# Layer 0's attention in rounds of four steps, with the maxima turned at round ends

### What is the reference?

```python
# layer 0: B, C, H, W = 8, 512, 32, 32; heads = 8; d = 64; N = 1024
xf = (x * cw[:, :, None, None]).reshape(B, C, N).transpose(0, 2, 1)
Q, K, V = (heads_split(xf @ W.T + b) for W, b in ((Wq, bq), (Wk, bk), (Wv, bv)))
scores = jnp.einsum('bhnd,bhmd->bhnm', Q, K) / d ** 0.5
bias = (1.0 - mf[:, :, :, None] * mf[:, :, None, :]) * NEG
w = jax.nn.softmax(scores + bias, axis=-1)
attn = jnp.einsum('bhnm,bhmd->bhnd', w, V).transpose(0, 2, 1, 3).reshape(B, N, C)
attn = attn @ Wo.T + bo
y = xf + attn
mu, var = y.mean(axis=-1, keepdims=True), y.var(axis=-1, keepdims=True)
y = (y - mu) * jax.lax.rsqrt(var + LN_EPS) * gamma + beta
# layer 1: projections of y, a second attention, a two-matrix MLP with mish, plus y
```

### What does the change do?

The steps now go in 16 rounds of four. `FLOW` lists for each round the order of TensorE's work ahead of the weighings: "S" a step's scores, "s" a search, "T" a turn of maxima in the middle of a round, a tuple a projection, and "in" that a search goes inside it. The four weighings of a round follow at its end, then the closing work. Four of the turns of maxima become closing work and are made in the bank `T10` of the scores; the second step of the next round waits until they are split. The square of the inverse deviation, the normals of the first half, their residuals, the output sums and the quarters of weights are given new places and in part another engine; of the normals only the first chunk stays in the bank `S0`, and the others are written over `y`. The arithmetic is the same. The diff is shown without the queue of SyncE, whose stores and loads follow the new rounds.

```diff
@@ -86,32 +86,47 @@
-ROUNDS = STEPS // 2
-EARLY = {19: ("wo", 0, 1)}
-LATE = {0: ("q", 2, 0), 1: ("k", 3, 0), 2: ("k", 3, 1), 3: ("q", 3, 0), 4: ("q", 3, 1), 7: ("q", 2, 1), 8: ("q", 1, 1),
-        11: ("q", 0, 1), 18: ("wo", 0, 0), 19: ("wo", 0, 2), 20: ("wo", 0, 3)}
-CLOSING = {**{4 * i + 4: ("z", i) for i in range(UNITS - 1)}, **{4 * i + 2: ("mx", i + 1) for i in range(UNITS - 1)}}
-MEAN_ROUND, VARIANCE_ROUND = 22, 26
-SUM_ROUNDS = [c for c, w in CLOSING.items() if w[0] == 'z']
-
-
-SEARCHES = {c: [] for c in range(ROUNDS)}
-for _r, _c in enumerate((0, 0, 1, 1, 1, 2, 2, 2)):
-    SEARCHES[_c].append((1, _r))
-for _i in range(2, UNITS):
-    for _r in range(2 * QT):
-        SEARCHES[4 * _i - 5 + _r // 2].append((_i, _r))
-
-
-
-
-PLACES = {c: ("between", "last") if c % 4 == 3 else ("ahead", "last") for c in range(ROUNDS) if SEARCHES[c]}
-PLACES[1], PLACES[2] = ("between", "inside", "last"), ("ahead", "behind", "last")
+
+ROUNDS = STEPS // 4
+PLAIN = ("s", "S", "S", "s", "S", "S", "s")
+FLOW = [
+    (("q", 2, 0), *PLAIN, "in", ("k", 3, 0), "s"),
+    ("s", "S", "S", "s", "in", ("k", 3, 1), "T", "S", "S", "s", "in", ("q", 3, 0), "s"),
+    (*PLAIN, "in", ("q", 3, 1), "s"),
+    PLAIN,
+    ("s", "S", "S", "s", "in", ("q", 2, 1), "S", "S", "s", ("q", 1, 1), "s"),
+    PLAIN,
+    (*PLAIN, "in", ("q", 0, 1), "s"),
+    PLAIN,
+    PLAIN,
+    ("s", "S", "S", "s", "S", "S", "T", "in", ("wo", 0, 0), "s"),
+    ("in", ("wo", 0, 1), "S", "S", "s", "in", ("wo", 0, 2), "S", "S", "s", "in", ("wo", 0, 3), "s"),
+    PLAIN,
+    PLAIN,
+    ("s", "S", "S", "s", "S", "S", "T"),
+    ("S", "S", "S", "S"),
+    ("S", "S", "S", "S"),
+]
+TURNS_INSIDE = {1: 1, 9: 5, 13: 7}
+CLOSING = {c: (("z", c // 2 - 1),) for c in range(2, ROUNDS, 2)}
+for _c, _i in ((2, 2), (4, 3), (6, 4), (10, 6)):
+    CLOSING[_c] += (("mx", _i),)
+CLOSING[11], CLOSING[13] = (("lm", 0),), (("lv", 0),)
+
+
+SEARCHES = [(i, r) for i in range(1, UNITS) for r in range(2 * QT)]
+SEARCHED = [sum(flow.count("s") + flow.count("in") for flow in FLOW[:c]) for c in range(ROUNDS + 1)]
+assert SEARCHED[-1] == len(SEARCHES)
 def closing(c):
-    return [w for w in (CLOSING.get(c), {MEAN_ROUND: ("lm", 0), VARIANCE_ROUND: ("lv", 0)}.get(c)) if w]
+    return CLOSING.get(c, ())
+
+
+def works(c):
+
+    return [("mx", TURNS_INSIDE[c]) if item == "T" else item for item in FLOW[c] if item == "T" or isinstance(item, tuple)]
 JOIN = [("z", 7), ("wo", 1, 0), ("wo", 1, 1), ("wo", 1, 2), ("wo", 1, 3), ("qk1", 0, 0), ("qk1", 1, 0), ("lm", 1),
@@ -127,10 +142,9 @@
         WORK.append(("mx", 0))
         BANK["mx", 0] = "S0"
 for _c in range(ROUNDS):
-    for _w in (EARLY.get(_c), LATE.get(_c), *closing(_c)):
-        if _w:
-            WORK.append(_w)
-            BANK[_w] = {"mx": "S0", "lv": "S1"}.get(_w[0], "F")
+    for _w in (*works(_c), *closing(_c)):
+        WORK.append(_w)
+        BANK[_w] = {"mx": "T10" if _w in closing(_c) else "S0", "lv": "S1"}.get(_w[0], "F")
 _n = 0
 for _w in JOIN:
     WORK.append(_w)
@@ -156,8 +170,8 @@
 QUARTERS = [(which, c) for which in ("wo", "wqk1", "wv1") for c in range(CC)]
-HIGHS = {14: (0, 1), 15: (2, 3), 18: (4, 5), 22: (6, 7), 26: (8, 9), 27: (10, 11)}
-LOWS = {15: (0, 1), 16: (2, 3), 19: (4, 5), 23: (6, 7)}
+HIGHS = {7: (0, 1, 2, 3), 9: (4, 5, 6, 7), 12: (8, 9), 13: (10, 11)}
+LOWS = {8: (0, 1), 9: (2, 3), 12: (4, 5)}
 DVE_ADDS = [s for s in range(STEPS) if s % NT in ((4, 5, 6, 7) if s // NT == UNITS - 1 else (7,))]
@@ -363,7 +377,7 @@
     def normed(g, o):
-        return yt[:, o, :] if g else bank["S0"]
+        return yt[:, o, :] if g or o else bank["S0"]
     def wqk_part(u, which, part):
         return wqk[u // 2][:, u % 2, which, part, :]
...
@@ -643,6 +663,8 @@
                         pe.wait_ge(al_ok, g * PAIRS + n + 1)
                     mm = product(dst, ((wo_part(0, o, c), ah[:, c, :]), (wo_part(0, o, c), al[:, c, :]),
                                        (wo_part(1, o, c), ah[:, c, :])), n == 0, n == CC - 1)
+                    if after and n < CC - 1:
+                        after(n)
                 if CC - 1 in chunks:
                     mm.then_inc(work_ps, 1)
...
@@ -708,8 +730,8 @@
                     pe.wait_ge(*added(work[1] * NT + NT - 1))
                     if work[1] == UNITS - 1:
-                        pe.wait_ge(x1h_ok, CC)
-                        pe.wait_ge(x1l_ok, CC)
+                        pe.wait_ge(x1h_ok, 1)
+                        pe.wait_ge(x1l_ok, 1)
                     for j in range(2):
                         mm = pe.matmul(dst[D * j:D * j + D, :], ones[:], zacc[work[1] % 2][:, j, :], start=True, stop=True)
                 elif kind == "mx":
@@ -777,7 +799,12 @@
                     pe.wait_ge(mx_in, 32 * (i + 1))
                 if s == 1:
                     for b in ("T10", "T11"):
-                        wait_evicted(last_in(b, NUMBER[LATE[0]]))
+                        wait_evicted(last_in(b, NUMBER[FLOW[0][0]]))
+
+                if s % 4 == 1:
+                    for work in closing(s // 4 - 1):
+                        if work[0] == "mx":
+                            wait_evicted(work)
                 wait(pe, exp_ok, s - 1)
                 for j in range(2):
...
@@ -819,28 +846,26 @@
                 if work == TURN_AFTER:
                     do(("mx", 0))
             for c in range(ROUNDS):
-                def search_at(place):
-                    for (unit, r), at_place in zip(SEARCHES[c], PLACES.get(c, ())):
-                        if at_place == place:
-                            search(unit, r)
-
-                if c in EARLY:
-                    do(EARLY[c])
-                search_at("ahead")
-                scores(2 * c)
-                search_at("between")
-                scores(2 * c + 1)
-                search_at("behind")
-                if c in LATE:
-                    do(LATE[c], after=lambda n: search_at("inside") if n == 1 else None)
-                search_at("last")
-                if c:
-                    weigh(2 * c - 2)
-                    weigh(2 * c - 1)
+                searches, steps = iter(SEARCHES[SEARCHED[c]:SEARCHED[c + 1]]), iter(range(4 * c, 4 * c + 4))
+                inside = False
+                for item in FLOW[c]:
+                    if item == "S":
+                        scores(next(steps))
+                    elif item == "s":
+                        search(*next(searches))
+                    elif item == "T":
+                        do(("mx", TURNS_INSIDE[c]))
+                    elif item == "in":
+                        inside = True
+                    elif inside:
+                        do(item, after=lambda n: search(*next(searches)) if n == 1 else None)
+                        inside = False
+                    else:
+                        do(item)
+                for s in range(4 * c, 4 * c + 4):
+                    weigh(s)
                 for work in closing(c):
                     do(work)
-            weigh(STEPS - 2)
-            weigh(STEPS - 1)
@@ -1010,8 +1035,9 @@
                     act.activation(rs[:], src, ACT.Ln, bias=eps[:]).then_inc(rl_ok, 1)
                     act.wait_ge(rl_ok, g + 1)
                     act.activation(rs[:], rs[:], ACT.Exp, scale=-0.5).then_inc(re_ok, 1)
-                    act.wait_ge(re_ok, g + 1)
-                    act.activation(sq[0][:], rs[:], ACT.Square).then_inc(r2_ok, 1)
+                    if g:
+                        act.wait_ge(re_ok, g + 1)
+                        act.activation(sq[0][:], rs[:], ACT.Square).then_inc(r2_ok, 1)
             def exps(s):
@@ -1083,27 +1109,39 @@
                     for which in (1, 0):
                         split_wqk(2 + work[1] // 2, which)
             for c in range(ROUNDS):
-                i, r = c // 4, c % 4
-                if c == 29:
-                    exps(2 * c)
+                i, second = c // 2, c % 2
                 for work in closing(c - 1):
-                    if work[0] in ("z", "lv"):
+                    if work[0] == "z" and c < 14:
                         evict(work)
-                if c != 29:
-                    exps(2 * c)
-                exps(2 * c + 1)
-                if LATE.get(c) in QK0:
-                    evict(LATE[c])
-                if r == 0 and i:
-                    keep_heads(i - 1)
-                if r == 1 and i:
-                    heads_high(i - 1)
+                steps = iter(range(4 * c, 4 * c + 4))
+                for item in FLOW[c]:
+                    if item == "S":
+                        s = next(steps)
+                        exps(s)
+                        if s == 53:
+                            square(0, 3)
+                        if s % 4 == 1 and second and 0 < i < UNITS - 1:
+                            heads_high(i - 1)
+                        if s == 49:
+                            square(0, 0)
+                            square(0, 1)
+                        if s == 57:
```

(200 more changed lines are left out.)

1 line of the change is left out of this document (removed).

### What does the profiler show before the change?

The page is one execution under the profiler, slowest core; times in us unless marked ns, Lnnn a source line. Parts: engine busy times, 40 slices in busy tenths (PEclk is TensorE's granted clock), DMA queues, the critical chain, the costliest instruction groups (busy, mean ns, idle before and its releaser), DMA issues.

```text
span 472.3 us, 5653 instructions; the slowest of 8 cores (468.7 to 472.3 us)
## 1 busy us (share of the span) xinstructions
PE 447.9 (95%) x2016; PEld 275.0 (58%) x2016; DVE 302.1 (64%) x392; ACT 235.2 (50%) x349; POOL 209.8 (44%) x167
## 2 busy tenths in 40 slices
PE   2599999999999999999999999998999999999997
PEld 2478877665655546655544487886333333338885
DVE  2697656547565766566866767837887878853222
ACT  2664234335353656135677515314778787865500
POOL 9343406435456699648896220000444434257000
PEclk9999999999999999999999999999999999999999
DMA  7832207347221541180302002777752520000022
GB/s 197 275 70 34 51 15 168 124 117 179 66 91 47 156 93 66 34 172 1 122 7 61 1 0 112 172 180 227 202 129 51 117 62 2 0 1 0 0 90 89
DMA packets 18346, 42.28 MB, mean 90 GB/s; under 512 B 2872, under 2 KB 3256, under 8 KB 17542
## 3 DMA queue, kind: packets, MB, share of 16 engines
q1 hardware_dynamic: 18318, 41.92, 33.5%
HBM read 28.01 MB, written 11.67 MB: 84 GB/s over the span
## 4 chain that ended last, share of the span: by engine, by line
PE 81%; DVE 6%; DMA 5%; issue 3%; ACT 3%; SPq 1%; POOL 1%; ACTq 0%; DVEq 0%; POOLq 0%
PE ps_t L624 15%; PE ps_of L624 14%; PE ps_of L889 12%; PE ps_of L801 10%; PE ps_s L767 7%; PE ps_t L785 5%; PE ps_t L786 5%; PE ps_t L874 5%; PE ps_s L874 2%; DMA x_raw<-in_x 2%; PE ps_s L624 2%; DVE x_low L1351 1%; DMA ks<-queries_keys 1%; PE ps_of L714 1%; DVE max_minus L1295 1%
## 5 line engine op out<-in xcount | busy, mean ns | idle before, releaser
L1295 DVE TENSOR_REDUCE max_minus<-ps_s 128x1 f32<-128x1024 f32 x64 | 78.2, 1222 | 54.3 <-PE ps_s L767 54.3
L1629 POOL TENSOR_TENSOR prob_sum<-prob_sum,prob 128x1024 f32<-128x1024 f32 x37 | 88.2, 2384 | 34.7 <-ACT prob L1023 33.0
L1023 ACT ACTIVATE prob<-ps_t 128x1024 f32<-128x1024 f32 x64 | 63.1, 1025 | 54.8 <-PE ps_t L786 54.8
L1678 POOL TENSOR_TENSOR vs<-values,zinv 128x128 f32<-128x128 f32 x32 | 13.1, 411 | 110.0 <-DVE zinv L1532 110.0
L801 PE MATMUL ps_of<-prob,values 128*64 128x512 f32 x256 | 61.8, 604 | 0.0
L889 PE MATMUL ps_of<-prob,vs 128*64 128x512 f32 x256 | 61.5, 604 | 0.0
L624 PE MATMUL ps_of<-x_high,w_qk 128*128 128x512 f32 x160 | 54.5, 405 | 2.0 <-DVE w_qk L1193 1.8
L1527 DVE TENSOR_REDUCE max<-ps_t 128x1 f32<-128x1024 f32 x43 | 51.5, 1218 | 7.0 <-PE ps_t L874 7.0
L1141 ACT ACTIVATE prob<-ps_t,max 128x1024 f32<-128x1024 f32 x43 | 47.9, 1116 | 16.2 <-DVE max L1527 16.1
L785 PE MATMUL ps_t<-qa,ka 128*128 128x512 f32 x128 | 52.1, 407 | 1.5 <-ACT prob L1023 1.4
L786 PE MATMUL ps_t<-qb,kb 128*128 128x512 f32 x128 | 50.3, 393 | 0.0
(11 more groups left out here) (187 smaller groups left out, 737.2 us busy)
## 6 DMA issues: line engine op xcount, KB each, us to landing
queries_keys<-part_high SPq DMA_DIRECT2D x16, 256.0 KB, 2.4
queries_keys<-part_low SPq DMA_DIRECT2D x16, 256.0 KB, 2.9
x_raw<-in_x SPq DMA_DIRECT2D x4, 512.0 KB, 8.3
w_qk_raw<-in_w_qk SPq DMA_DIRECT2D x4, 512.0 KB, 14.7
w_v_raw<-in_w_v SPq DMA_DIRECT2D x2, 1024.0 KB, 11.7
qs<-queries_keys SPq DMA_DIRECT2D x16, 128.0 KB, 3.7
ks<-queries_keys SPq DMA_DIRECT2D x16, 128.0 KB, 5.1
w_raw<-in_w SPq DMA_DIRECT2D x2, 1024.0 KB, 6.6
```

The source lines that it names most:

```text
L1023: act.activation(prob[s % 4][:].rearrange("p j n -> p (j n)"), ps_t[s % 2][:].rearrange("p j n -> p (j n)"), ACT.Exp).then_inc(exp_ok, 1)
L1295: dve.tensor_reduce(nmax[i % 2][:, r:r + 1], ps_s[:], AX_X, ALU.max, negate=True).then_inc(max_ok, 1)
L1629: pool.tensor_tensor(zacc[i % 2][:], prob[(s - 1) % 4][:] if t == 1 else zacc[i % 2][:], prob[s % 4][:], ALU.add).then_inc(zacc_ok, 1)
```

### How long did it take before?

| what | value |
|---|---|
| median of the timed runs | 473.78 us (473.26 to 474.29) |
| the profiled execution, its own time | 474.06 us |
| its span, slowest core / fastest core | 472.3 / 468.7 us |
| granted TensorE clock, mean | 1.00 |
| busy: PE, PEld | 447.9 us (95%), 275.0 us (58%) |
| busy: DVE, ACT, POOL | 302.1 us (64%), 235.2 us (50%), 209.8 us (44%) |
| on the chain that ended last: PE, DVE, DMA | 81%, 6%, 5% |
| mean of one: reduction of a search on DVE, exponential on ACT, add on POOL | 1222 ns, 1025 ns, 2384 ns |
| busy in 100 to 300 us, 20 us each, PE | 19.1 to 20.0 us |

### Did it help?

The edit cost 0.96% of the run time.

The changed kernel takes 478.30 us (478.21 to 478.54) against 473.77 us for the kernel before on the same chip: the ratio is 1.0096 with a 95% interval from 1.0079 to 1.0114. It is slower by 4.5 us, where 470.4 us was forecast. The profiled execution took 478.37 us, with spans of 473.2 to 476.6 us over the cores and a granted clock of 1.00, so the clock has no part in it.

What follows compares the result with a forecast made beforehand. It took TensorE's own stream as the bound in layer 0's attention; -5.2 us from gathered weighings and turns and +1.8 us of bursts net -3.4 us off 473.78 us, giving 470.4 us, range 467.5 to 473.9 us.

Steps and rivals of the forecast that it cites:

- the joins: Layer 0's attention on TensorE: 31 weighing groups become 16, 15 joins at 0.28 us each, a gain of 4.2 us.
- the turns of the maxima, moved beside a weighing: TensorE at round ends: these turns, with entering a group, should give back about 1.0 us more.
- The weighings' share: TensorE, per join: eight weighings take 1.86 us as their own group, 1.71 us inside sixteen; 0.15 us saved.
- the share of the searches: TensorE, per join: a search behind a group lasts 0.74 us, one in midstream 0.61 us; 0.13 us saved.
- VectorE between the searches: Second round of a unit: three VectorE operations make the third search 0.45 us late in six rounds; 2.7 us against 1.6 us.
- The end of the attention: Unit's end: two more low parts and residuals on VectorE before the last heads, a cost of about 0.7 us.
- GpSimd may hold an exponential: Around the first layer norm's variance: GpSimd, slow in its sums, may delay an exponential; no size given.
- The way to the other side: Each burst of four waits 0.4 us or more for VectorE or GpSimd, 16 rounds; about 475 us; slower given 0.11.
- 1.8 us of new waits: VectorE's added cost in layer 0's attention: 2.7 - 1.6 + 0.7 = +1.8 us.
- 5.2 us of gain: TensorE in layer 0's attention: 4.2 us from joining weighing groups plus about 1.0 us from group entries and moved turns.

### Why was the prediction wrong?

**The main cause.** The change is slower because it puts a search directly behind the turn of the maxima in four rounds, and that search waits until VectorE has split what was turned. TensorE stood 1.13 us each time, 4.5 us in all, of which the list of waits shows 3.5 us. With nothing but this wait removed the kernel took 474.4 us in place of 478.3 us, level with the 473.8 to 474.2 us of the kernel before. That it is level, and not the forecast 3.4 us faster, is because the joins gave less than was read and a late third search (2.4 us) and longer projections (1.8 us) took up what they gave. The wait for the split had lost its reason with the change itself: it kept the search out of the bank that the turn used, and the change had moved the turn to another bank.

**The step that failed: the turns of the maxima, moved beside a weighing, were to give time back.** The prediction booked the turns at round ends, with the entries of the groups, as a gain of 1.0 us, from the spacing on TensorE alone. On TensorE's stream the eight turns went from 1.4 us to 5.5 us, a loss of 4.1 us. What the prediction left unread were two lines of code that stand beside each other: the new order of the round, which begins with a search where the old one began with scores, and the condition in the search. In the kernel before, four score multiplications stood between turn and search (PE's timeline of before):

```profile
91.89 0.27 PE L717 MATMUL ps_s<-consts,max_minus 128*8 128x128 f32 x1
91.92 0.48 PE L785 MATMUL ps_t<-qa,ka 128*128 128x512 f32 x1
...
92.69 0.39 PE L786 MATMUL ps_t<-qb,kb 128*128 128x512 f32 x1
93.04 0.70 PE L767 MATMUL ps_s<-ka,qa 128*128 128x512 f32 x2
```

From turn to search it is 1.15 us there and 1.16 us in the changed kernel, two operations of 0.28 us on VectorE and the passage to it and back. But before, TensorE did four multiplications in that time and lost only about 0.1 us; in the changed kernel it did none. At a turn of the changed kernel that started at 114.92, the scores that were free to run started at 116.62, behind the search that had waited till 116.08. The Trainium skill says in "TensorE: Matmul & The Clock Gate", section "The mechanism", that multiplications start and end strictly in program order; the trace agrees. So a wait at the head of a round is paid in full, however much free work stands behind it. The kernel before, with its search pulled ahead in the same way, showed the same gap of 1.16 us and took 477.0 us in place of 474.2 us.

**The price of a join: right in kind, too high in size.** The prediction read 0.28 us for each pair of weighing groups joined, 4.2 us for fifteen. In the kernel without the two waits (472.0 us), thirteen groups parted again cost 3.9 us, 0.30 us each; but the trace puts about a third of that down to sums that came to wait for VectorE, which leaves about 0.2 us, so the near agreement is in part luck. In the changed kernel the weighings gave 1.9 us (60.0 to 58.1 us) and the searches, single waits aside, about 0.5 us: 2.4 us for fifteen joins, 0.16 us each. The weighings' share of 0.15 us was nearly right, and the share of the searches came only in part. On core 4 the searches behind a group fell from 19 to 7, but 13 searches in place of 1 now stand in a projection just where their reduction ends, and they pay the same start, 0.34 us from first to second multiplication in place of 0.23 us. The weighings use 64 columns of the array and the scores 128, and a switch cost time at each side of a group: a search behind it took 0.74 us where one in midstream took 0.61 us, and the weighing started 0.32 us behind the last multiplication of the search ahead of it where 0.23 us is the rhythm. The Trainium skill, "TensorEngine Tiling (Array Packing)", section "Key Properties", says that a change of tiling mode drains TensorE; the trace agrees with a cost at the switch, but does not show what makes it.

**The term that was mis-sized: VectorE between the searches.** The prediction placed the third search of a round 0.45 us late in six rounds, behind VectorE's three operations for the normaliser and the heads: 2.7 us, in place of 1.6 us of waits in the kernel before. The waits were 0.35 us, in four rounds, and with the short stalls round them they were worth 2.4 us: in the kernel without the wait for the split, moving these three operations behind the second search's reduction took the time from 474.4 to 472.0 us. The place and nearly the sum were right; the prediction took the count too high and the cost of one too low (2.4 / 4 = 0.6 us).

**What was not in the sum.** The 13 searches that now stand in a projection just as their reduction ends also start 0.32 to 0.35 us behind the multiplication ahead of them, in place of 0.23 us, and layer 0's projections together took 1.8 us more (24.8 to 26.05 us and 11.05 to 11.6 us). Two turns in the middle of a round waited 0.9 us for the last reduction. The end of the attention was booked at 0.7 us and cost 0.56 us. The prediction also said that GpSimd may hold an exponential round the first layer norm's variance, and put it at nothing in the sum. This came in part: VectorE's and ScalarE's timelines of the changed kernel show an addition of 3.02 us where 1.22 us is usual, and an exponential that waits for it.

```profile
237.68 3.02 DVE L1352 TENSOR_TENSOR prob_sum<-prob_sum,prob 128x1024 f32<-128x1024 f32 x1
240.81 1.02 ACT L1049 ACTIVATE prob<-ps_t 128x1024 f32<-128x1024 f32 x1 [1.77 <-DVE prob_sum L1352]
```

GpSimd added over the same stretch. It happened twice, once here and once at 181 us, ahead of the layer norm, and each time a weighing waited 0.4 us. The scores waited 0.4 us for exponentials where they had waited 1.4 us, so the two waits for exponentials together went from 1.4 us to 1.1 us.

**The way to the other side.** The prediction gave its rival as 0.4 us or more of waiting in each of sixteen bursts, on top of 1.8 us of new waits, 475 us. By its own terms that is 6.4 + 1.8 - 5.2 us = +3.0 us, 476.8 us; the 475 us leaves the 1.8 us out. The direction came true by another way: not a load spread over all bursts but one order in four rounds. With both waits gone (the one for the split, and the third search's for its reduction), the kernel in rounds of four is faster than before, 0.9953 of its time, 2.2 us; that, and not 5.2 us of gain less 1.8 us of new waits, is what the change is worth without them, since a join gives less than was read and the projections and the end take their part too.

### What carries over to other kernels?

When work is reordered on an engine that runs in program order, read for each instruction that moved what it waits for and what used to cover that wait; a turn of 0.03 us on TensorE had a tail of 1.1 us on VectorE that only the scores behind it had hidden. When a buffer is moved, look for the waits that guarded the old one: they stay correct, guard nothing, and are still paid. A join of groups can be priced from the trace of before only roughly (0.28 us read, 0.16 to 0.30 us measured), and it is earned only where no wait ends in the same place.

### What did the runs show of the hardware?

A wait that is only just met costs more than the profile shows as a wait. After the search that stood for the split in the changed kernel, and in midstream, the next multiplication came 0.54 us and 0.45 us behind the search's start. Inside a projection it was like this in the changed kernel (PE's timeline):

```profile
129.54 0.39 PE L644 MATMUL ps_of<-x_high,w_qk 128*128 128x512 f32 x1
129.88 0.73 PE L789 MATMUL ps_s<-ka,qa 128*128 128x512 f32 x2
130.45 0.39 PE L644 MATMUL ps_of<-x_high,w_qk 128*128 128x512 f32 x1
```

with VectorE's reduction, which this search waits for, from 128.60 to 129.83:

```profile
127.46 1.22 DVE L1352 TENSOR_TENSOR prob_sum<-prob_sum,prob 128x1024 f32<-128x1024 f32 x1
128.60 1.23 DVE L1333 TENSOR_REDUCE max_minus<-ps_s 128x1 f32<-128x1024 f32 x1
```

The search starts 0.34 us behind a multiplication where 0.23 us is the rhythm, and the next one 0.57 us behind it where 0.45 us is. No idle time is booked for either, and the two make 0.23 us.

VectorE's residuals slowed down when they came to run beside GpSimd. The tile rows of the residual (times in ns, least, median, most) of before and then of the changed kernel:

```profile
L1271 DVE SCALAR_TENSOR_TENSOR y<-x_high,consts,x_low x4: 743/747/747, 262.2 to 264.1; 128x512 f32<-128x512 f32 x4
```

```profile
L1312 DVE SCALAR_TENSOR_TENSOR y<-x_high,consts,x_low x4: 970/1439/1775, 275.5 to 281.9; 128x512 f32<-128x512 f32 x4
```

and GpSimd's timeline of the changed kernel there:

```profile
273.31 3.43 POOL L1694 TENSOR_TENSOR w_qk<-w_qk_raw,w_qk 128x512 fp32r<-128x512 f32 x2 [8.28 <-DVE prob_sum L1352]
276.70 6.38 POOL L1694 TENSOR_TENSOR w_v<-w_v_raw,w_v 128x512 fp32r<-128x512 f32 x4
```

The same operation with the same shapes took 1.3 to 2.4 times as long while GpSimd subtracted, and GpSimd's took 1.7 and 1.6 us each where the four of before took 5.00 us, 1.25 us each. The two stretches were disjoint before, with the residuals ended at 264.9 and GpSimd's subtractions begun at 269.88. The Trainium skill states in "SBUF — State Buffer", section "SBUF: two separate sides", that an operation of VectorE with two inputs in SBUF and one of GpSimd that reads SBUF block each other on a shared pair of ports; the trace agrees, as both lengthen. The chain that ended last runs along VectorE there, and the end of the attention is 0.56 us longer, with one new wait of TensorE for the last heads (0.29 us). That these slower residuals make it up was not tried.
